# Edge gather and segment sums of a graph network: fourteen of a slot's 25 tiles with split products, their upper parts passed to VectorE through PSUM in four rounds

## The chip, the core and the metric

The kernel runs on one NeuronCore of one Trainium2 chip. TensorE (PE in the profile), VectorE (DVE), ScalarE (ACT) and GpSimd (POOL) each take their instructions in order and wait for one another by semaphores; SyncE (SP) issues loads. The metric is the device time of one launch in microseconds.

## The reference

12500 nodes with 16 features, 400000 edges sorted by target, 8 features per edge, three layers. `ew` is 8 x 256.

```python
h = relu(layernorm(x))
for i in range(3):
    W   = (edge_attr @ ew[i] + eb[i]).reshape(E, 16, 16)
    msg = einsum('ei,eio->eo', h[src], W)
    agg = segment_sum(msg, dst, num_segments=12500)
    h   = agg + h @ rw[i] + rb[i]
    h   = relu(batchnorm(h))            # layers 0 and 1; layer 2: relu(h)
return x + h @ pred_w + pred_b
```

## The kernel before

An edge's message is linear in its source row (16 numbers, D) and in the products of that row with the 8 edge features (128 numbers, FD). So the kernel sums, for a window of 112 target nodes, the 144 numbers (D + FD) of every edge, and applies the weights to the sums. The work is cut into **slots** of 3200 edges: 25 tiles of 128 edges, 125 slots to a layer, 375 in all. Slot k is `layer * G + b * SLOTS + u`; edge buffers go by u, of which there are five.

For each slot:

- **Source rows.** Sixteen tiles are fetched by POOL, one indirect DMA each (`gather`, L439, into `xg`). Nine are picked by one-hot products on PE (`pick`, L1035: eight matmuls a tile, four banks in turn), masked by DVE (`take_picks`, L631) and reduced (L636), the nine in two halves of five and four. The one-hots for it come from ACT (`compare_keys`, L879 and L883: sixteen instructions a slot).
- **Products.** DVE multiplies rows and features into `xp` (`multiply`, L586, one instruction of 25 x 128 elements); ACT copies the rows beside them (`copy_rows`, L894).
- **Split tiles.** For the first CUT = 7 tiles the 144 numbers are split into an upper part with short mantissa and the rest. DVE masks the bits (`cut_upper`, L655, `xp` to `xcut` in `cut_room`), ACT copies `xcut` into `xparts` (`copy_upper`, L843), DVE subtracts `xcut` from `xp` into `xparts` (`take_lower`, L663). PE then takes both parts in one matmul of 288 columns (L988); a tile that is not split takes two passes of 144 columns (L991, two records a tile).
- **Sums.** `sum_tiles` adds 25 tiles in PSUM, bank 0. ACT copies the lower sums (`copy_lower`, L838), DVE joins them (`join`, L670), PE transposes (L1001, L1002), ACT copies the result out (`copy_sums`, L847, L848), and every fourth slot PE applies the weights and DVE adds four windows to `agg` (`add`, L679).

All loops are unrolled; the order on each engine is the order in which the code is written. DVE's order in slot k: products of k, join of k-1, features of k+1, five picks of k+1 and their reduction, cut and subtraction of k, one-hots of the targets of k+1 (L579), four picks and their reduction, masks of k+2 (L617), and after every fourth slot the four additions. PE's order: nine picks of k+1 with the transposes of k-1 among them, then the sums of k. POOL may be up to about five slots ahead, since `xg`, `idx` and `ea` have five buffers. Between layers POOL waits for the new node table; before the first slot of a layer the nodes are split once (`split_nodes`, L594, L598, L599).

Of the kernel before, what the change touches and what calls it, by code (L numbers as in the profile page):

```python
# [5 lines left out]
P = 128  # L6
ALU = mybir.AluOpType
# [8 lines left out]
TILES = 25  # L16
# [7 lines left out]
CUT = 7  # L24
# [7 lines left out]
ROOM = 3  # L32
# [7 lines left out]
def gnn_kernel(nc, x, src, dst, edge_attr, edge_w, edge_b, root_w, root_b, gamma, beta, pred_w, pred_b, out):  # L40
# [33 lines left out]
    with ExitStack() as ctx:  # L74
# [6 lines left out]
        def sem(name):  # L81
# [6 lines left out]
        xp = [sb(f"xp{i}", [P, TILES, D + FD]) for i in range(PAIR)]  # L88
# [3 lines left out]
        cut_room = sb("cut_room", [P, ROOM, SUB * NODE_P])  # L92
        xcut = cut_room[:].rearrange("p a b -> p (a b)")[:, 0:CUT * (D + FD)].rearrange("p (a b) -> p a b", b=D + FD)
        xparts = sb("xparts", [P, CUT, 2, D + FD], F32R)
        xg = [sb(f"xg{u}", [P, TILES, D]) for u in range(SLOTS)]
        key = [sb(f"key{i}", [P, PICKED, P], I16) for i in range(KEYS)]
# [12 lines left out]
        nodes_raw, nodes_cut = (t[:].rearrange("p a b -> p (a b)")[:, 0:FOLD * SELW]  # L109
                                .rearrange("p (k f d) -> p k f d", k=FOLD, d=D) for t in xp)  # L110
# [5 lines left out]
        USED = max(PER * D, FOLD * SELW)  # L116
        assert FOLD == 1 << FOLD_BITS and USED + GP <= TILES * (D + FD) and G <= P
        assert GP <= HALF * SELW and PER * D <= HALF * SELW
        src_pick = (xp[0][:].rearrange("p a b -> p (a b)")[:, USED:USED + GP].bitcast(I32)
# [3 lines left out]
        key16 = key[KEYS - 1][0:G, :, :]  # L123

        assert N <= 1 << 15 and G * TILES <= TILES * (D + FD)
        dst_at = (xp[1][:].rearrange("p a b -> p (a b)")[:, 0:G * TILES]
                  .rearrange("p (g j) -> p g j", g=G))
# [4 lines left out]
        x_nm = xp[0][0:NODE_P, :, :].rearrange("p a b -> p (a b)")[:, 0:PER * D].rearrange("p (m d) -> p m d", d=D)  # L132

        stage = [cut_room[0:NODE_P, 0, u * SUB * D:(u + 1) * SUB * D].rearrange("p (a b) -> p a b", b=D)
                 for u in range(SLOTS)]
        hT = [sb(f"hT{u}", [D, SUB, NODE_P]) for u in range(SLOTS - ROOM)]
        hT += [cut_room[0:D, i, :].rearrange("d (a b) -> d a b", b=NODE_P) for i in range(ROOM)]
# [56 lines left out]
        p_zT, p_zxT = bank[1][:, 0:WIN], bank[1][0:D, WIN:2 * WIN]  # L194
# [58 lines left out]
        s_upper = sem("upper_parts_set")  # L253
        s_lower = sem("lower_parts_set")
# [158 lines left out]
        def _(pool):  # L413
# [39 lines left out]
        def _(dve):  # L453
# [95 lines left out]
            def segments_far(layer):  # L549
                with dve.Fori(0, G) as g:  # L550
# [7 lines left out]
                    products(xp[0], xp[0][:, :, 0:D], far_ea[:]).then_inc(s_fprod, 1)  # L558
# [24 lines left out]
            def products(buf, rows_of, features):  # L583
                xj = rows_of.unsqueeze(2).to_broadcast([P, TILES, F, D])
                ef = features.unsqueeze(3).to_broadcast([P, TILES, F, D])
                return nc.vector.tensor_tensor(  # L586
                    buf[:, :, D:D + FD].rearrange("p j (f d) -> p j f d", d=D), xj, ef, ALU.mult)
# [34 lines left out]
            def take_picks(layer, b, u, half):  # L622
# [16 lines left out]
            def multiply(layer, b, u):  # L639
# [4 lines left out]
                dve.wait_ge(s_gath[u], body * (16 * FETCHED) + 16 * FETCHED)  # L644

                dve.wait_ge(s_xg, k * 2 + 2)
                dve.wait_ge(s_seg, k + CREDIT - 1)
                products(xp[k % PAIR], xg[u][:], p_ea[k % PAIR]).then_inc(s_prod, 1)
# [46 lines left out]
            def segments(layer):  # L695
# [104 lines left out]
        def _(act):  # L800
# [87 lines left out]
            def copy_rows(layer, b, u):  # L888

                k = layer * G + b * SLOTS + u  # L890
                act.wait_ge(s_gath[u], (layer * BODIES + b) * (16 * FETCHED) + 16 * FETCHED)
                act.wait_ge(s_xg, k * 2 + 2)
                act.wait_ge(s_seg, k + CREDIT - 1)
                nc.scalar.activation(xp[k % PAIR][:, :, 0:D], xg[u][:], ACT.Copy).then_inc(s_xc, 1)  # L894

            def copy_segments(layer):
                for u, half in ((0, 0), (0, 1), (1, 0), (1, 1)):
                    compare_keys(layer, 0, u, half)
                for b, first, last in bodies(act):
                    for u in range(SLOTS):  # L900
                        k = layer * G + b * SLOTS + u
                        if not (first and u == 0):
                            copy_lower(k - 1)
                        copy_rows(layer, b, u)
                        if not (first and u == 0):
                            copy_sums(layer, b * SLOTS + u - 1)
                        copy_upper(k)
# [26 lines left out]
        def _(pe):  # L934
# [47 lines left out]
            def sum_tiles(products, onehots):  # L982


                for j in (*range(CUT - 1), *range(CUT, TILES), CUT - 1):
                    ends = dict(start=j == 0, stop=j == CUT - 1)
                    if j < CUT:
                        last = nc.tensor.matmul(p_parts, onehots[:, j, :],  # L988
                                                xparts[:, j, :, :].rearrange("p a b -> p (a b)"), **ends)
                    else:  # L990
                        nc.tensor.matmul(p_z, onehots[:, j, :].bitcast(F32), products[:, j, :], **ends)  # L991
# [19 lines left out]
            def segment_sums_far(layer):  # L1011
                with pe.Fori(0, G) as g:
                    pe.wait_ge(s_fprod, layer * G + g + 1)
                    apart(pe)
                    with pe.Fori(0, FAR) as w:
                        m = (layer * G + g) * FAR + w
                        pe.wait_ge(s_fhot, m + 1)
                        sum_tiles_far(xp[0], hot[0]).then_inc(s_fseg, 1)
# [34 lines left out]
            def segment_sums(layer):  # L1053
# [7 lines left out]
                for b, first, last in bodies(pe):  # L1061
                    for u in range(SLOTS):
                        k = layer * G + b * SLOTS + u
                        for t in range(PICKED):
# [3 lines left out]
                            if t == 3 and not (first and u == 0):  # L1068
                                transposes_of(k - 1)
                            if t == 5 and not (first and u == 0) and ends_quad(b * SLOTS + u - 1):  # L1070
# [63 lines left out]
```

## Time and profile before

| | us |
|---|---|
| median of three runs | 7962.0 (7961.26 to 7965.17) |
| the profiled execution, as timed | 7963.87 |
| its span in the profile | 7962.1 |
| PE busy | 7595.9 (95%) |
| DVE busy | 6860.3 (86%) |
| POOL busy | 5857.9 (74%) |
| ACT busy | 5045.9 (63%) |

The mean granted TensorE clock was 0.969 of full speed. An engine's busy share counts its instructions alone. An indirect DMA on POOL is busy for its own record only; the time in which POOL's sequencer prepares the next is put down as "issue". On DVE and ACT an instruction that depends on nothing recent starts about 0.08 us (DVE) or 0.09 us (ACT) before the record of the one ahead has ended, so that the step from start to start is that much shorter than a duration.

### The profile page before, as it was taken

The numbers are of one execution on the slowest core, as the hardware profiler recorded it, in microseconds if no ns is written. First come the engines' busy times: TensorE is split into PE (matmuls) and PEld (weight loads), VectorE is DVE, ScalarE is ACT, GpSimd is POOL, SyncE is SP. The second block draws the span as 40 slices with busy tenths as digits, with TensorE's granted clock in tenths as the row PEclk, the third lists the DMA queues.
The fourth block names the chain that finished last, engine by engine and source line by source line (L and its number), as shares of the span: only waits on it lengthen the run. The fifth ranks groups of instructions, "written<-read, shape, count | busy, mean of one in ns | idle before, by whom it ended". The sixth has DMA issues, their size and how long they took to land.

```text
span 7962.1 us, 122061 instructions
## 1 busy us (share of the span) xinstructions
PE 7595.9 (95%) x44926; PEld 7164.7 (90%) x44926; DVE 6860.3 (86%) x7407; ACT 5045.9 (63%) x8079; POOL 5857.9 (74%) x6010
## 2 busy tenths in 40 slices
PE   6999999999999899999999999989999999999998
PEld 4999999899999699999999989969999999999997
DVE  6999998888888799988888888879998888888885
ACT  5666666666666666666666666656666666666664
POOL 5777777777777577777777777757777777777774
PEclk8999999999999799999999999979999999999998
DMA  4111111111111111111111111111111111111110
GB/s 42 28 28 30 28 28 28 28 26 27 28 28 26 23 28 30 28 28 28 26 28 28 26 28 27 27 24 27 30 28 28 28 26 28 28 26 28 28 26 20
DMA packets 497076, 219.24 MB, mean 28 GB/s; under 512 B 303728, under 2 KB 447728, under 8 KB 496478
## 3 DMA queue, kind: packets, MB, share of 16 engines
q1 hardware_dynamic: 255300, 159.40, 8.0%
q0 software_dynamic: 192000, 49.54, 7.6%
q10 hardware_dynamic: 49178, 2.46, 0.7%
q8 instruction: 359, 5.88, 0.3%
q14 instruction: 239, 1.96, 0.1%
HBM read 207.43 MB, written 3.49 MB: 26 GB/s over the span
## 4 chain that ended last, share of the span: by engine, by line
POOL 67%; issue 21%; PE 9%; DVE 1%; ACT 0%; ACTq 0%; DMA 0%; POOLq 0%; DVEq 0%
POOL xg L439 67%; PE bank L1035 5%; PE bank L991 2%; PE bank L1093 1%; PE bank L1105 1%; PE bank L978 1%; PE bank L988 0%; ACTq L804 0%; ACT agg L819 0%; DMA node_table<-rows 0%; POOLq L304 0%; PE bank L1007 0%; PE bank L1008 0%; ACTq L805 0%; DVE xp L586 0%
## 5 line engine op out<-in xcount | busy, mean ns | idle before, releaser
L439 POOL DMA_INDIRECT xg<-node_table,idx x6000 | 5857.1, 976 | 2024.4 <-issue 1874.7
L1035 PE MATMUL bank<-nodes,low_hot 128*128 128x400 f32 x27000 | 5163.7, 349 | 76.4 <-DVE spread L631 57.3
L1035 PEld LDWEIGHTS bank<-nodes,low_hot 128*128 128x128 f32 x27000 | 4935.1, 190 | 221.2 <-DVE spread L631 122.5
L879 ACT ACTIVATE distance<-key,low_id 128x640 bf16<-128x640 int16 (+1 forms) x3000 | 2074.9, 762 | 107.5 <-ACT low_hot L883 72.9
L883 ACT ACTIVATE low_hot<-distance,one 128x640 fp32r<-128x640 bf16 (+1 forms) x3000 | 2070.3, 761 | 0.0
L631 DVE TENSOR_TENSOR spread<-mask,bank 128x400 f32<-128x400 uint8 x3375 | 1718.1, 563 | 212.3 <-PE bank L1035 212.0
L991 PE MATMUL bank<-xp,hot 128*112 128x144 f32 x13500 | 1719.2, 286 | 0.0
L586 DVE TENSOR_TENSOR xp<-xg,bank 128x3200 f32<-128x3200 f32 x375 | 1306.8, 3485 | 451.8 <-DMA xg<-node_table,idx 450.6
L991 PEld LDWEIGHTS bank<-xp,hot 128*112 128x112 f32 x13500 | 1682.1, 177 | 0.0
L843 ACT ACTIVATE xparts<-cut_room 128x1008 fp32r<-128x1008 f32 x375 | 393.5, 1049 | 1840.5 <-DVE cut_room L655 1840.5
L636 DVE TENSOR_REDUCE xg<-spread 128x80 f32<-128x2000 f32 x750 | 1520.9, 2028 | 25.8
L579 DVE TENSOR_TENSOR hot<-bank,dst_rel 128x2800 fp32r<-128x2800 f32 x375 | 1150.2, 3067 | 0.0
L847 ACT ACTIVATE zT<-bank 128x112 f32<-128x112 f32 x375 | 99.1, 264 | 729.1 <-PE bank L1002 722.7
L988 PE MATMUL bank<-xparts,hot 128*112 128x288 f32 x2625 | 506.7, 310 | 0.0
L663 DVE TENSOR_TENSOR xparts<-xp,cut_room 128x1008 fp32r<-128x1008 f32 x375 | 453.1, 1208 | 12.9
L988 PEld LDWEIGHTS bank<-xparts,hot 128*112 128x112 f32 x2625 | 396.9, 176 | 7.4 <-issue 4.4
L1001 PE MATMUL bank<-ident,z 112*128 112x112 f32 x375 | 107.0, 285 | 178.2 <-DVE z L670 176.5
L1001 PEld LDWEIGHTS bank<-ident,z 112*128 112x128 f32 x375 | 52.1, 139 | 232.1 <-DVE z L670 232.0
L655 DVE TENSOR_SCALAR cut_room<-xp 128x1008 int32<-128x1008 int32 x375 | 259.7, 693 | 0.0
L679 DVE TENSOR_TENSOR agg<-agg,bank 16x112 f32 x375 | 96.3, 257 | 141.8 <-DVE agg L679 128.0
L894 ACT ACTIVATE xp<-xg 128x400 f32<-128x400 f32 x375 | 199.0, 531 | 9.9 <-DMA xg<-node_table,idx 8.8
L670 DVE TENSOR_TENSOR z<-z_lower,bank 112x144 f32<-112x144 f32 x375 | 112.0, 299 | 93.5 <-ACT z_lower L838 93.5
(104 smaller groups left out, 1570.8 us busy)
## 6 DMA issues: line engine op xcount, KB each, us to landing
key<-edge_keys SPq DMA_DIRECT2D x375, 288.0 KB
xg<-node_table,idx POOLq DMA_INDIRECT x6000
ea<-in_edge_attr SPq DMA_DIRECT2D x375, 64.0 KB
ea<-in_edge_attr SPq DMA_DIRECT2D x375, 36.0 KB
idx<-in_src SPq DMA_DIRECT2D x375, 8.0 KB
node_table<-rows SPq DMA_DIRECT2D x3, 781.2 KB
xp<-node_table SPq DMA_DIRECT2D x9, 192.0 KB
xp<-in_x SPq DMA_DIRECT2D x2, 781.2 KB
```

The lines of the kernel that those rows point to most:

```text
L439: pool.indirect_dma_start(out=xg[u][:, j, :], out_offset=None, in_=table[:, :], in_offset=bass.IndirectOffsetOnAxis(ap=idx[u][:, j:j + 1], ...
L579: return nc.vector.tensor_tensor(buf[:], p_col.unsqueeze(1).to_broadcast([P, TILES, WIN]), rel.unsqueeze(2).to_broadcast([P, TILES, WIN]), ...
L586: return nc.vector.tensor_tensor(buf[:, :, D:D + FD].rearrange("p j (f d) -> p j f d", d=D), xj, ef, ALU.mult)
L631: nc.vector.tensor_tensor(spread[:, t - t0, :, :], mask[k % PAIR][:, t, :].unsqueeze(1).to_broadcast([P, D, FINE]), p_sel[t % BANKS].rearr ...
L636: nc.vector.tensor_reduce(xg[u % SLOTS][:, FETCHED + t0:FETCHED + t1, :], spread[:, 0:t1 - t0, :, :], AX_X, ALU.add).then_inc(s_xg, 1)
L663: nc.vector.tensor_tensor(xparts[:, :, 1, :], xp[k % PAIR][:, 0:CUT, :], xcut, ALU.subtract).then_inc(s_lower, 1)
L843: nc.scalar.activation(xparts[:, :, 0, :], xcut, ACT.Copy).then_inc(s_upper, 1)
L879: nc.scalar.activation(distance[f][:, 0:tiles.stop - tiles.start, :], key[u % KEYS][:, tiles, :], ACT.Abs, bias=low_id[:, f:f + 1]).then_i ...
L883: nc.scalar.activation(low_hot[:, f, tiles, :], distance[f][:, 0:tiles.stop - tiles.start, :], ACT.Relu, bias=one[:], scale=-1.0).then_inc ...
L988: last = nc.tensor.matmul(p_parts, onehots[:, j, :], xparts[:, j, :, :].rearrange("p a b -> p (a b)"), **ends)
L991: nc.tensor.matmul(p_z, onehots[:, j, :].bitcast(F32), products[:, j, :], **ends)
L1035: last = nc.tensor.matmul(p_sel[t % BANKS], low_hot[:, f, t, :], nodes[i][:, f, :, :].rearrange("p d f -> p (d f)"), start=(f, i) == (0, 1 ...
```

## The change

- CUT goes from 7 to 14. The buffer for products is one tensor, `xbig`: the 14 split tiles once (`xs`), the 11 whole tiles twice (`xw`, by the slot's parity).
- DVE multiplies in two instructions (`multiply_split` with 14 x 128 elements, `multiply_whole` with 11 x 128); `cut_upper` now stands between them and works on 2016 elements.
- `take_lower` becomes four rounds of 504 elements each. ACT, after copying all 2016 upper numbers to `xparts`, copies a quarter of them into `p_cut` (bank 1), DVE subtracts `p_cut` from `xbig` into `xparts`, and only then may ACT write the next quarter there. On DVE the rounds stand behind the first four picks of slot k+1.
- `copy_rows` is two copies on ACT. The transposes move from bank 1 to bank 0, and go behind pick 4 instead of 3; PE's sums wait until they have been copied out.
- `hT` has four buffers in `cut_room` instead of three; the sources of the picks are loaded into `key_all` at the start. The far path (`*_far`), which these inputs don't enter, uses `x_far`.

```diff
-CUT = 7
+CUT = 14
+ROUNDS = 4
...
+        xbig = sb("xbig", [P, CUTS + PAIR * WHOLES])
+        xs = xbig[:, 0:CUTS].rearrange("p (a b) -> p a b", b=WIDTH)
...
-        xparts = sb("xparts", [P, CUT, 2, D + FD], F32R)
+        xparts = sb("xparts", [P, 2, CUT, WIDTH], F32R)
...
+        p_cut = bank[1][:, 0:ROUND]
...
+                    if lower_of is not None and t < ROUNDS:
+                        take_lower(lower_of, t)
...
+            def multiply_split(layer, b, u):
...
+                if k:
+                    dve.wait_ge(s_lower, ROUNDS * k)
+                products(xs, xg[u][:, 0:CUT, :], p_ea[k % PAIR][:, 0:CUT, :]).then_inc(s_first_prod, 1)
...
-            def cut_upper(layer, b, u):
-
-                k = layer * G + b * SLOTS + u
-                dve.wait_ge(s_xc, k + 1)
-                dve.wait_ge(s_prod, k + (1 + CREDIT))
-                nc.vector.tensor_scalar(xcut.bitcast(I32), xp[k % PAIR][:, 0:CUT, :].bitcast(I32), -(1 << 12), None,
+                products(xw[k % PAIR], xg[u][:, CUT:TILES, :], p_ea[k % PAIR][:, CUT:TILES, :]).then_inc(s_prod, 1)
+
+            def cut_upper(k):
+
+                dve.wait_ge(s_xc, 2 * k + 1)
+                dve.wait_ge(s_first_prod, k + 1)
+                if k:
+                    dve.wait_ge(s_upper, k)
+                nc.vector.tensor_scalar(xcut.bitcast(I32), xbig[:, 0:CUTS].bitcast(I32), -(1 << 12), None,
                                         ALU.bitwise_and).then_inc(s_cut, 1)
...
+            def take_lower(k, r):
+
+                here = slice(r * ROUND, (r + 1) * ROUND)
+                lower = xparts[:, 1, :, :].rearrange("p a b -> p (a b)")
+                dve.wait_ge(s_round, ROUNDS * k + r + 1)
                 dve.wait_ge(s_seg, k + CREDIT)
-                nc.vector.tensor_tensor(xparts[:, :, 1, :], xp[k % PAIR][:, 0:CUT, :], xcut,
-                                        ALU.subtract).then_inc(s_lower, 1)
+                nc.vector.tensor_tensor(lower[:, here], xbig[:, here], p_cut, ALU.subtract).then_inc(s_lower, 1)
...
                 act.wait_ge(s_cut, k + 1)
-                nc.scalar.activation(xparts[:, :, 0, :], xcut, ACT.Copy).then_inc(s_upper, 1)
+                nc.scalar.activation(xparts[:, 0, :, :].rearrange("p a b -> p (a b)"), xcut, ACT.Copy)
+                for r in range(ROUNDS):
+                    if k + r:
+                        act.wait_ge(s_lower, ROUNDS * k + r)
+                    last = nc.scalar.activation(p_cut, xcut[:, r * ROUND:(r + 1) * ROUND], ACT.Copy)
+                    last.then_inc(s_round, 1)
+                act.wait_ge(s_round, ROUNDS * k + ROUNDS)
+                act.sem_inc(s_upper, 1)
...
-                        pe.wait_ge(s_xc, k + 1)
+                        pe.wait_ge(s_xc, 2 * k + 2)
...
-                        pe.wait_ge(s_lower, k + 1)
-                        sum_tiles(xp[k % PAIR], hot[k % PAIR]).then_inc(s_seg, 1)
+                        pe.wait_ge(s_lower, ROUNDS * k + ROUNDS)
+                        if k:
+                            pe.wait_ge(s_zT, k)
+                        sum_tiles(xw[k % PAIR], hot[k % PAIR]).then_inc(s_seg, 1)
```

DVE, one slot in the middle of a layer, before; L586 are the products, L631 the masked picks, L655 the cut, L663 the subtraction:

```order
L586 TENSOR_TENSOR xp<-xg,bank 128x25x128
L670 TENSOR_TENSOR z<-z_lower,bank 112x144
L693 COPY bank<-ea 128x200
L631 TENSOR_TENSOR spread<-mask,bank 128x400 x5
L636 TENSOR_REDUCE xg<-spread 128x80
L655 TENSOR_SCALAR cut_room<-xp 128x1008
L663 TENSOR_TENSOR xparts<-xp,cut_room 128x7x144
L579 TENSOR_TENSOR hot<-bank,dst_rel 128x2800
```

The same stretch of DVE now; L603 are the products, L648 the picks, L681 the cut, L690 the rounds of the subtraction:

```order
L603 TENSOR_TENSOR xbig<-xg,bank 128x14x128
L681 TENSOR_SCALAR cut_room<-xbig 128x2016
L603 TENSOR_TENSOR xbig<-xg,bank 128x11x128
L696 TENSOR_TENSOR z<-z_lower,bank 112x144
L719 COPY bank<-ea 128x200
L648 TENSOR_TENSOR spread<-mask,bank 128x400
L690 TENSOR_TENSOR xparts<-xbig,bank 128x504
L648 TENSOR_TENSOR spread<-mask,bank 128x400
L690 TENSOR_TENSOR xparts<-xbig,bank 128x504
L648 TENSOR_TENSOR spread<-mask,bank 128x400
```

The cut went ahead of the second part of the products, and the subtraction alternates with the picks (two more pairs, a fifth pick and the reduction follow).

ACT, from the copy of the lower sums to the next slot's comparison of keys, before; L838 is `copy_lower`, L894 `copy_rows`, L847 and L848 `copy_sums`, L843 `copy_upper`:

```order
L838 ACTIVATE z_lower<-bank 112x144
L894 ACTIVATE xp<-xg 128x25x16
L847 ACTIVATE zT<-bank 128x112
L848 ACTIVATE zxT<-bank 16x112
L843 ACTIVATE xparts<-cut_room 128x7x144
L879 ACTIVATE distance<-key,low_id 128x640 x4
```

The same stretch of ACT now:

```order
L930 ACTIVATE xbig<-xg 128x14x16
L867 ACTIVATE z_lower<-bank 112x144
L937 ACTIVATE xbig<-xg 128x11x16
L872 ACTIVATE xparts<-cut_room 128x2016
L876 ACTIVATE bank<-cut_room 128x504 x4
L883 ACTIVATE zT<-bank 128x112
L884 ACTIVATE zxT<-bank 16x112
L915 ACTIVATE distance<-key_all,low_id 128x640 x4
```

The copy of the rows is in two, the four copies to PSUM (L876) are new, and the copies of the transposed sums went behind them.

## Rows read from the trace of the kernel before

**Rows 1.** Page: the chain that ended last, and POOL's gathers among the groups

```profile
POOL 67%; issue 21%; PE 9%; DVE 1%; ACT 0%; ACTq 0%; DMA 0%; POOLq 0%; DVEq 0%
...
L439 POOL DMA_INDIRECT xg<-node_table,idx x6000 | 5857.1, 976 | 2024.4 <-issue 1874.7
```

**Rows 2.** Timeline (start us, us): each layer's first and last products, a layer's first gather

```profile
152.06 3.49 DVE L586 TENSOR_TENSOR xp<-xg,bank 128x3200 f32<-128x3200 f32 x1 [0.20 <-DVE xg L636]
...
2631.05 3.49 DVE L586 TENSOR_TENSOR xp<-xg,bank 128x3200 f32<-128x3200 f32 x1 [2.99 <-DMA xg<-node_table,idx]
...
2693.58 0.94 POOL L439 DMA_INDIRECT xg<-node_table,idx  x1 [63.96 <-DMA node_table<-rows]
...
2753.38 3.49 DVE L586 TENSOR_TENSOR xp<-xg,bank 128x3200 f32<-128x3200 f32 x1 [0.20 <-DVE xg L636]
...
5260.16 3.49 DVE L586 TENSOR_TENSOR xp<-xg,bank 128x3200 f32<-128x3200 f32 x1 [3.05 <-DMA xg<-node_table,idx]
...
5382.38 3.49 DVE L586 TENSOR_TENSOR xp<-xg,bank 128x3200 f32<-128x3200 f32 x1 [0.20 <-DVE xg L636]
...
7884.34 3.49 DVE L586 TENSOR_TENSOR xp<-xg,bank 128x3200 f32<-128x3200 f32 x1 [2.95 <-DMA xg<-node_table,idx]
```

**Rows 3.** Timeline of DVE: a slot early in the second layer, without additions

```profile
3020.89 3.48 DVE L586 TENSOR_TENSOR xp<-xg,bank 128x3200 f32<-128x3200 f32 x1
3025.16 0.30 DVE L670 TENSOR_TENSOR z<-z_lower,bank 112x144 f32<-112x144 f32 x1 [0.80 <-ACT z_lower L838]
...
3028.04 0.57 DVE L631 TENSOR_TENSOR spread<-mask,bank 128x400 f32<-128x400 uint8 x1 [0.38 <-PE bank L1035]
...
3030.80 0.68 DVE L655 TENSOR_SCALAR cut_room<-xp 128x1008 int32<-128x1008 int32 x1
3031.52 1.21 DVE L663 TENSOR_TENSOR xparts<-xp,cut_room 128x1008 fp32r<-128x1008 f32 x1
3032.64 3.07 DVE L579 TENSOR_TENSOR hot<-bank,dst_rel 128x2800 fp32r<-128x2800 f32 x1
...
3039.70 3.48 DVE L586 TENSOR_TENSOR xp<-xg,bank 128x3200 f32<-128x3200 f32 x1
```

**Rows 4.** Timeline of DVE: the end of a slot with the four additions

```profile
3000.02 0.39 DVE L617 TENSOR_TENSOR mask<-bank,fine 128x225 uint8<-128x225 f32 x1
...
3002.61 3.49 DVE L586 TENSOR_TENSOR xp<-xg,bank 128x3200 f32<-128x3200 f32 x1
```

**Rows 5.** Timeline: the products of a slot late in the first layer

```profile
2035.89 3.49 DVE L586 TENSOR_TENSOR xp<-xg,bank 128x3200 f32<-128x3200 f32 x1 [2.64 <-DMA xg<-node_table,idx]
```

**Rows 6.** Timeline, all engines: gathers beside the subtraction and the nodes' cut

```profile
2004.28 1.21 DVE L663 TENSOR_TENSOR xparts<-xp,cut_room 128x1008 fp32r<-128x1008 f32 x1
2004.76 1.55 POOL L439 DMA_INDIRECT xg<-node_table,idx  x1 [0.30 <-issue]
...
2728.55 1.41 POOL L439 DMA_INDIRECT xg<-node_table,idx  x1 [0.30 <-issue]
2728.85 0.99 DVE L594 TENSOR_SCALAR xp<-xp 128x1600 int32<-128x1600 int32 x1 [0.22 <-DVE agg L544]
```

**Rows 7.** Timeline of ACT in the slot of rows 3

```profile
3031.51 1.05 ACT L843 ACTIVATE xparts<-cut_room 128x1008 fp32r<-128x1008 f32 x1 [4.75 <-DVE cut_room L655]
...
3043.65 0.29 ACT L838 ACTIVATE z_lower<-bank 112x144 f32<-112x144 f32 x1
3043.84 0.53 ACT L894 ACTIVATE xp<-xg 128x400 f32<-128x400 f32 x1
```

**Rows 8.** Timeline of PE in the same slot: picks, sums, picks

```profile
3026.27 7.54 PE L1035 MATMUL bank<-nodes,low_hot 128*128 128x400 f32 x40
3033.65 0.95 PE L988 MATMUL bank<-xparts,hot 128*112 128x288 f32 x6
3034.44 4.57 PE L991 MATMUL bank<-xp,hot 128*112 128x144 f32 x36
...
3038.98 5.99 PE L1035 MATMUL bank<-nodes,low_hot 128*128 128x400 f32 x32
```

More of the change, by code:

```diff
@@ L31 @@
 NODE_P = 125
-ROOM = 3
+ROOM = 4
 SUB = 4
@@ L86, in gnn_kernel @@
         ea = [sb(f"ea{u}", [P, TILES, F]) for u in range(SLOTS)]
-        xp = [sb(f"xp{i}", [P, TILES, D + FD]) for i in range(PAIR)]
+        WIDTH = D + FD
+        CUTS, WHOLES = CUT * WIDTH, (TILES - CUT) * WIDTH
+        ROUND = CUTS // ROUNDS
+        assert CUT <= FETCHED and CUTS % ROUNDS == 0 and ROUND <= 512
+        xbig = sb("xbig", [P, CUTS + PAIR * WHOLES])
+        xs = xbig[:, 0:CUTS].rearrange("p (a b) -> p a b", b=WIDTH)
+        xw = [xbig[:, CUTS + i * WHOLES:CUTS + (i + 1) * WHOLES].rearrange("p (a b) -> p a b", b=WIDTH)
+              for i in range(PAIR)]
+        x_far = xbig[:, 0:CUTS + WHOLES].rearrange("p (a b) -> p a b", b=WIDTH)
         hot = [sb(f"hot{i}", [P, TILES, WIN], F32R) for i in range(PAIR)]
-        cut_room = sb("cut_room", [P, ROOM, SUB * NODE_P])
-        xcut = cut_room[:].rearrange("p a b -> p (a b)")[:, 0:CUT * (D + FD)].rearrange("p (a b) -> p a b", b=D + FD)
-        xparts = sb("xparts", [P, CUT, 2, D + FD], F32R)
+        cut_room = sb("cut_room", [P, CUTS])
+        xcut = cut_room[:]
+        assert ROOM * SUB * NODE_P <= CUTS
+        xparts = sb("xparts", [P, 2, CUT, WIDTH], F32R)
         xg = [sb(f"xg{u}", [P, TILES, D]) for u in range(SLOTS)]
-        key = [sb(f"key{i}", [P, PICKED, P], I16) for i in range(KEYS)]
+        key_all = sb("key_all", [P, KEYS, PICKED, P], I16)
+        key = [key_all[:, i, :, :] for i in range(KEYS)]
         low_hot = sb("low_hot", [P, FOLD, PICKED, P], F32R)
@@ L107, in gnn_kernel @@
         nodes = [sb(f"nodes{i}", [P, FOLD, D, FINE], F32R) for i in range(2)]
-        nodes_raw, nodes_cut = (t[:].rearrange("p a b -> p (a b)")[:, 0:FOLD * SELW]
-                                .rearrange("p (k f d) -> p k f d", k=FOLD, d=D) for t in xp)
+        NODES = FOLD * SELW
+        nodes_raw, nodes_cut = (xbig[:, i * NODES:(i + 1) * NODES].rearrange("p (k f d) -> p k f d", k=FOLD, d=D)
+                                for i in range(2))
         dst_rel = sb("dst_rel", [P, G, TILES], I16)
@@ L122, in gnn_kernel @@
         src_int = key_f.bitcast(I32)
[L123 to L127, printed above, removed]
+        key16 = key_all[0:G, KEYS - 1, :, :]
+        assert N <= 1 << 15 and USED + G * TILES <= CUTS + PAIR * WHOLES and 2 * NODES <= CUTS + PAIR * WHOLES
+        dst_at = xbig[:, USED:USED + G * TILES].rearrange("p (g j) -> p g j", g=G)
         agg = sb("agg", [D, N + WIN])
         rows = sb("rows", [NODE_P, PER, D])
-        x_nm = xp[0][0:NODE_P, :, :].rearrange("p a b -> p (a b)")[:, 0:PER * D].rearrange("p (m d) -> p m d", d=D)
-        stage = [cut_room[0:NODE_P, 0, u * SUB * D:(u + 1) * SUB * D].rearrange("p (a b) -> p a b", b=D)
+        x_nm = xbig[0:NODE_P, 0:PER * D].rearrange("p (m d) -> p m d", d=D)
+        stage = [cut_room[0:NODE_P, u * SUB * D:(u + 1) * SUB * D].rearrange("p (a b) -> p a b", b=D)
                  for u in range(SLOTS)]
         hT = [sb(f"hT{u}", [D, SUB, NODE_P]) for u in range(SLOTS - ROOM)]
-        hT += [cut_room[0:D, i, :].rearrange("d (a b) -> d a b", b=NODE_P) for i in range(ROOM)]
+        hT += [cut_room[0:D, i * CN:(i + 1) * CN].rearrange("d (a b) -> d a b", b=NODE_P) for i in range(ROOM)]
         w_all = sb("w_all", [P, L, D])
@@ L620, in set_masks, with take_picks @@
                     ALU.is_equal).then_inc(s_mask, 1)
-            def take_picks(layer, b, u, half):
+            def take_picks(layer, b, u, half, lower_of=None):
                 k = layer * G + b * SLOTS + u
@@ L980, in _, with sum_tiles @@
             root_products(0)
-            def sum_tiles(products, onehots):
+            def sum_tiles(wholes, onehots):
                 for j in (*range(CUT - 1), *range(CUT, TILES), CUT - 1):
@@ L988, in sum_tiles @@
                         last = nc.tensor.matmul(p_parts, onehots[:, j, :],
[L989 removed]
+                                                xparts[:, :, j, :], **ends)
                     else:
[L991 removed]
+                        nc.tensor.matmul(p_z, onehots[:, j, :].bitcast(F32), wholes[:, j - CUT, :], **ends)
                 return last
```

61 lines of the change are left out of this document (36 added, 25 removed).

## The prediction

> **What bounds the kernel now.** I read the chain of work that ended last first: 67% of the span is POOL's gathers and 21% is issue, the time between them [rows 1]. The reader should see that the end of a layer is set by the last gather, although POOL is busy only 74% and PE 95%. The timeline of the products agrees: the last products of each layer started after a wait of about 3 us for the gathered rows, and POOL's next gather 63.96 us after the previous one had ended, which puts that end at 2629.62, 1.4 us before the products [rows 2]. One gather takes 0.94 us and 0.30 of issue, so 16 take 20.0 us undisturbed. Over layer 1 POOL took (5260.16 - 1.4 - 2693.58) / 125 = 20.52 us for a slot [rows 2].
>
> POOL starts a layer 59.8 us ahead of DVE (2693.58 against 2753.38), and early in a layer the other engines are faster than POOL: a slot takes 3039.70 - 3020.89 = 18.81 us and DVE waits for no gather in it [rows 3]. Four additions add 3002.61 - 3000.02 = 2.59 us from masks to products where 0.30 is usual (0.39 less the overlap of 0.08), so 2.3 us every fourth slot [rows 4]. That is 18.81 + 2.3 / 4 = 19.4 us; the lead is used up after some 35 slots, and from then on DVE waits for POOL, 2.64 us in the slot shown [rows 5]. So DVE, ACT and PE have little room: anything that lifts the engines' own pace from 19.4 to over 20.5 makes them the bound.
>
> **DVE's own work in a slot.** I take the slot of [rows 3], 18.81 us, and remove its two waits, with the overlap that returns: 0.80 + 0.08 for the joined sums, 0.38 + 0.08 for PE. That leaves 17.47 us from start to start.
> - Products: one of 3.48 becomes two. 3200 elements at 0.96 GHz are 3.33 us, so the fixed part is 0.15. 1792 elements take 1.87 + 0.15 = 2.02, 1408 take 1.47 + 0.15 = 1.62. In steps: 3.40 goes; 2.05 (the cut waits for the result, so without overlap and with the 0.04 seen between L655 and L663) and 1.54 come.
> - Cut: 1008 elements in 0.68 are two a cycle (0.525) and 0.16; 2016 take 1.21. The next instruction doesn't depend on it: a step of 1.13 for the 0.72 of now.
> - Subtraction: the step of 1.12 (3031.52 to 3032.64) goes; four of 504 elements come, 0.525 + 0.15 = 0.675 each. That a source in PSUM costs no more is seen in L579, 2800 elements with a PSUM source in 3.07. Four steps of 0.59 = 2.37.
> - Sum: 17.47 - 3.40 - 0.72 - 1.12 + 2.05 + 1.13 + 1.54 + 2.37 = 19.32 us. The shorter slot of PE doesn't enter it.
>
> **The wait that the change adds.** There is one `p_cut`. ACT may write quarter r+1 only when DVE has subtracted quarter r, and DVE's next subtraction stands in its queue ahead of the next pick, so everything on DVE stands behind it. The trace shows no ACT copy into PSUM. By slope, 1008 elements in 1.05 and 400 in 0.53 give 0.2 fixed; from PSUM 144 elements take 0.29, 0.17 fixed [rows 7]. 504 elements are 0.42, so 0.59 to 0.63 by the nearest rows; I take 0.60, and 0.42 with no fixed part at all as the lower end. A semaphore between engines costs 0.03 (L655 ends at 3031.48, ACT's L843 starts at 3031.51). A round trip is 0.675 + 0.03 + 0.60 + 0.03 = 1.335 us. Between two subtractions DVE has work of 0.59 + 0.48 (a pick: 400 elements, 0.42 + 0.15 less overlap) = 1.07. So DVE waits 0.26 us three times. The first round is nearly met: the cut ends at 2.05 + 1.21 = 3.26 after the slot's start, ACT copies 2016 elements (1.68 + 0.21, less 0.09) until 5.1 and the quarter until 5.7, and DVE comes there after 2.05 + 1.13 + 1.54 + 0.22 + 0.27 + 0.48 = 5.69: 0.03. Together 0.82, and a slot of 19.32 + 0.82 = **20.14 us**; with additions 22.44.
>
> **What lies beside it.** ACT ends the rounds at 9.7, then transposed sums and the sixteen key instructions until about 21.3 (3043.65 - 3031.51 - 0.95 = 11.2 us for the keys), so the first copy of rows of the next slot ends near 21.6, which is 1.5 into it; the cut wants it at 2.05. That is cover of 0.5 us. PE: seven tiles go from two passes to one. The sums take 0.79 for six split tiles (3033.65 to 3034.44) and 4.3 for 18 whole ones, 0.13 and 0.24 a tile, so it saves 0.75 of the 18.8 us that PE's loop takes now [rows 8]. PE needs 18.0 and its new wait for the last subtraction (10.4 into the slot) comes before it is through with the picks (near 14). Costed at nothing, under DVE's 20.14. The added barrier on the transposed sums is met at 10.3 too.
>
> **POOL.** A gather that started while L663 held DVE took 1.55 instead of 0.94 and ended 0.82 after L663 did; one whose second half met the nodes' cut took 1.41 and ended 0.12 after it [rows 6]. So both subtraction and cut stop the gathers today, and that is POOL's 0.52 us over 20.0. The Trainium skill (SBUF — State Buffer, Who interferes with whom) says that a VectorE instruction with two SBUF inputs, or in a two-port mode, keeps GpSimd out of a shared port pair; the first half speaks for this change, the second against it, and it infers that two inputs leave descriptor generation alone, which [rows 6] contradict. The new subtraction has one SBUF input, as all of DVE's other instructions that don't show such a delay. The cut of 1.21 stays. The nodes' cut began 0.30 into its gather, ended at 1.29 and cost 0.47, its end less 0.82. By that a cut of 1.21 that begins in the first half of a gather costs 1.21 - 0.82 = 0.4 to 0.9; one that begins later reaches over the start of the next, 1.25 after this one's, and costs what is left of it there less 0.12, 0.4 to 1.1. About 0.7 on average, for a POOL slot of 20.7. POOL begins 59.8 us ahead, so it would bind only over (59.8 + 2566 - 1) / 125 = 21.0.
>
> **The sum.** A layer has 124 steps from first to last products, 30 of them with additions: 124 x 20.14 + 30 x 2.3 = 2566.4 us. Now they are 2479.0, 2506.8 and 2502.0, together 7487.7 [rows 2]. So +211.5. The last slot of a layer ends its rounds at 10.4 instead of 5.5, most of it under the messages of the quad before, some 1.5 us a layer: +5. On the profiled execution's 7963.9 that is 8180; the median is 1.9 lower, so **8178 us**, 2.7% slower.
>
> **Rivals.**
> - *POOL stays the bound and is freed* (faster). If the rounds cost DVE no wait, its slot is 19.32 + 2.3 x 30 / 124 = 19.88, under POOL's 20.0, and removing L663 shortens the gathers. With the least that the longer cut costs, 0.4: 20.4 x 125 = 2550 against the 5260.16 - 1.4 - 2693.58 = 2565 of layer 1 [rows 2], so about 3 x 15 = 45 us, 7917; with a cut that costs nothing 2500, so 195 less, 7767. It decides at a round trip of 1.07. Against it: the trip has 0.675 of subtraction and 0.42 of pure copying, 1.095 already.
> - *No fixed part in ACT's copy to PSUM*: 0.18 x 3 x 372 = 200 less, 7980, the edge of no change. The Trainium skill (ScalarE: Activation LUTs, Step-by-step: what each stage is for) says that ScalarE writes PSUM faster than SBUF, without a figure; no row here shows it, and it can only move the time toward this end.
> - *POOL binds behind the longer cut*, if the phase is always near the worst: 1.1 a slot, 21.1 x 125 = 2638, some 10 us a layer over DVE: 8210. With rounds of 0.65 besides, 8250.
> - *The cut loses its two elements a cycle* in the new buffer: +1.05 x 372 = 8570. Both operands are contiguous as before.
>
> **Chances.** Forecast (rounds of 0.52 to 0.66, which give 8090 to 8245) 0.80; freed POOL 0.05; free rounds 0.06, with two thirds of it within 0.2% of the time of now; POOL behind the cut 0.06; slow cut 0.03. The range from 8080 to 8250 holds the first and fourth. Under 0.2% (16 us) a measurement can't tell from no change: faster 0.05, within 0.04, slower 0.91.
>
> **What would show it.** Right: products at steps of 20.1 and 22.4 us from a layer's first to its last slot, with no wait for gathers; three waits of about 0.26 for ACT's quarter before L690; L876 near 0.60; gathers beside L690 undisturbed and one a slot lengthened by the cut. Wrong: waits for DMA before the products (then POOL's pace decides), L876 under 0.5, or a wait of the cut for the rows (ACT too full).

## The result and the profile after

The changed kernel takes 8206.4 us (median of 8, 8204.6 to 8207.4) against 7960.5 (median of 8, 7949.6 to 7965.6): a ratio of 1.031, 95% interval 1.0299 to 1.0321. It is slower by 246 us. The forecast was 8178 us, 216 over the 7962.0 of before.

The page of the changed kernel: busy times, and the groups that answer to those of [rows 1, 3, 7].

```profile
PE 7380.6 (90%) x42301; PEld 6887.0 (84%) x42301; DVE 7583.4 (92%) x8907; ACT 6247.8 (76%) x9954; POOL 5963.0 (73%) x6010
...
L455 POOL DMA_INDIRECT xg<-node_table,idx x6000 | 5962.2, 994 | 2120.7 <-issue 1862.8
...
L876 ACT ACTIVATE bank<-cut_room 128x504 f32<-128x504 f32 x1500 | 886.2, 591 | 838.7 <-DVE xparts L690 838.7
...
L690 DVE TENSOR_TENSOR xparts<-xbig,bank 128x504 fp32r<-128x504 f32 x1500 | 1018.8, 679 | 210.8 <-ACT bank L876 210.8
...
L681 DVE TENSOR_SCALAR cut_room<-xbig 128x2016 int32<-128x2016 int32 x375 | 453.8, 1210 | 38.8 <-ACT xbig L930 4.6
```

PE has 215 us less work and DVE 723 us more. POOL's gathers take 105 us more than before [rows 1], although the long subtraction that stopped them is gone. A quarter's copy to PSUM takes 0.591 us, and DVE idled 210.8 us before its subtractions, all of it for that copy. No wait for a gather stands before the products any more. The timeline gives the layers, beside [rows 2]:

```profile
2722.68 2.01 DVE L603 TENSOR_TENSOR xbig<-xg,bank 128x1792 f32<-128x1792 f32 x1
...
2789.68 0.94 POOL L455 DMA_INDIRECT xg<-node_table,idx  x1 [121.29 <-DMA node_table<-rows]
...
2849.63 2.01 DVE L603 TENSOR_TENSOR xbig<-xg,bank 128x1792 f32<-128x1792 f32 x1
...
5421.63 2.01 DVE L603 TENSOR_TENSOR xbig<-xg,bank 128x1792 f32<-128x1792 f32 x1
```

The second layer takes 2572.0 us from first to last products, where it took 2506.8 (the others likewise 2572, from 2479.0 and 2502.0). POOL stood idle for 121 us before its first gather for that layer (2789.68), twice the 64 of before: its last gather had ended 54 us before DVE began the layer's last slot, where it was 1.4 us before the change. I call this distance, from the end of a slot's sixteenth gather to its products, the lead of POOL. One slot in the middle of that layer on DVE (compare [rows 3]; L603 products, L681 the cut, L648 a pick, L690 a round of the subtraction):

```profile
3721.38 2.01 DVE L603 TENSOR_TENSOR xbig<-xg,bank 128x1792 f32<-128x1792 f32 x1
3723.48 1.21 DVE L681 TENSOR_SCALAR cut_room<-xbig 128x2016 int32<-128x2016 int32 x1
3724.61 1.61 DVE L603 TENSOR_TENSOR xbig<-xg,bank 128x1408 f32<-128x1408 f32 x1
...
3726.63 0.56 DVE L648 TENSOR_TENSOR spread<-mask,bank 128x400 f32<-128x400 uint8 x1
3727.13 0.68 DVE L690 TENSOR_TENSOR xparts<-xbig,bank 128x504 fp32r<-128x504 f32 x1
3727.72 0.56 DVE L648 TENSOR_TENSOR spread<-mask,bank 128x400 f32<-128x400 uint8 x1
3728.47 0.68 DVE L690 TENSOR_TENSOR xparts<-xbig,bank 128x504 fp32r<-128x504 f32 x1 [0.18 <-ACT bank L876]
...
3741.55 2.01 DVE L603 TENSOR_TENSOR xbig<-xg,bank 128x1792 f32<-128x1792 f32 x1
```

The slot takes 20.17 us. From one subtraction to the next are 1.34 us, and 0.18 of it shows as idle; the pick's end would have overlapped with the next instruction by 0.08, so each of the three trips costs 0.26. The same slot on ACT, beside [rows 7] (L872 copies all upper parts, L876 a quarter, L930 the next slot's rows):

```profile
3724.73 1.89 ACT L872 ACTIVATE xparts<-cut_room 128x2016 fp32r<-128x2016 f32 x1 [1.25 <-DVE cut_room L681]
3726.52 0.57 ACT L876 ACTIVATE bank<-cut_room 128x504 f32<-128x504 f32 x1
3727.84 0.59 ACT L876 ACTIVATE bank<-cut_room 128x504 f32<-128x504 f32 x1 [0.75 <-DVE xparts L690]
...
3742.77 0.39 ACT L930 ACTIVATE xbig<-xg 128x224 f32<-128x224 f32 x1 [0.17 <-ACT low_hot L919]
```

ACT waits 0.75 us for DVE in each trip, DVE 0.18 for ACT. The copy of the rows ends at 3743.16, 0.5 us before the cut of that slot.

POOL in the same slot (compare [rows 6]):

```profile
3722.43 0.94 POOL L455 DMA_INDIRECT xg<-node_table,idx  x1 [0.30 <-issue]
3723.68 1.83 POOL L455 DMA_INDIRECT xg<-node_table,idx  x1 [0.30 <-issue]
3725.82 0.94 POOL L455 DMA_INDIRECT xg<-node_table,idx  x1 [0.30 <-issue]
```

One gather a slot is held by the cut, by 0.89 us here. Over the whole trace each of the 366 cuts that run beside gathers holds exactly one, by 0.76 us on average, and of the 724 gathers that start while L690 runs none takes longer than 0.96 us. In the second layer the lead is 36 us and stays there from the twentieth slot to the last.

### The profile page after: what moved, and what is told of

It reads as the page before. It is cut to its first block and busy times, and to the rows that moved or that the text cites. A ratio compares the mean times of both kernels' runs of the same rounds, so it can differ in the third digit from the quotient of the medians.

```text
span 8203.1 us, 122434 instructions
## 1 busy us (share of the span) xinstructions
PE 7380.6 (90%) x42301; PEld 6887.0 (84%) x42301; DVE 7583.4 (92%) x8907; ACT 6247.8 (76%) x9954; POOL 5963.0 (73%) x6010
## 5 line engine op out<-in xcount | busy, mean ns | idle before, releaser
L455 POOL DMA_INDIRECT xg<-node_table,idx x6000 | 5962.2, 994 | 2120.7 <-issue 1862.8
L915 ACT ACTIVATE distance<-key_all,low_id 128x640 bf16<-128x640 int16 (+1 forms) x3000 | 2075.1, 762 | 110.4 <-ACT low_hot L919 74.8
L648 DVE TENSOR_TENSOR spread<-mask,bank 128x400 f32<-128x400 uint8 x3375 | 1807.1, 562 | 24.4 <-PE bank L1079 24.1
L655 DVE TENSOR_REDUCE xg<-spread 128x80 f32<-128x2000 f32 x750 | 1520.8, 2028 | 25.8
L876 ACT ACTIVATE bank<-cut_room 128x504 f32<-128x504 f32 x1500 | 886.2, 591 | 838.7 <-DVE xparts L690 838.7
L603 DVE TENSOR_TENSOR xbig<-xg,bank 128x1792 f32<-128x1792 f32 x750 | 1358.1, 1811 | 0.5 <-issue 0.5
L872 ACT ACTIVATE xparts<-cut_room 128x2016 fp32r<-128x2016 f32 x375 | 707.5, 1887 | 694.7 <-DVE cut_room L681 694.7
L690 DVE TENSOR_TENSOR xparts<-xbig,bank 128x504 fp32r<-128x504 f32 x1500 | 1018.8, 679 | 210.8 <-ACT bank L876 210.8
L1035 PE MATMUL bank<-xbig,hot 128*112 128x144 f32 x8250 | 1073.4, 286 | 0.0
L1035 PEld LDWEIGHTS bank<-xbig,hot 128*112 128x112 f32 x8250 | 1036.1, 177 | 0.0
L1032 PE MATMUL bank<-xparts,hot 128*112 128x288 f32 x5250 | 856.6, 302 | 0.0
L1032 PEld LDWEIGHTS bank<-xparts,hot 128*112 128x112 f32 x5250 | 747.0, 175 | 7.7 <-issue 4.4
L681 DVE TENSOR_SCALAR cut_room<-xbig 128x2016 int32<-128x2016 int32 x375 | 453.8, 1210 | 38.8 <-ACT xbig L930 4.6
L930 ACT ACTIVATE xbig<-xg 128x224 f32<-128x224 f32 x375 | 146.9, 392 | 66.7 <-ACT low_hot L919 65.7
```

Of the source, the lines that this page charges most:

```text
L455: pool.indirect_dma_start(out=xg[u][:, j, :], out_offset=None, in_=table[:, :], in_offset=bass.IndirectOffsetOnAxis(ap=idx[u][:, j:j + 1], ...
L603: return nc.vector.tensor_tensor(buf[:, :, D:D + FD].rearrange("p j (f d) -> p j f d", d=D), xj, ef, ALU.mult)
L648: nc.vector.tensor_tensor(spread[:, t - t0, :, :], mask[k % PAIR][:, t, :].unsqueeze(1).to_broadcast([P, D, FINE]), p_sel[t % BANKS].rearr ...
L655: nc.vector.tensor_reduce(xg[u % SLOTS][:, FETCHED + t0:FETCHED + t1, :], spread[:, 0:t1 - t0, :, :], AX_X, ALU.add).then_inc(s_xg, 1)
L690: nc.vector.tensor_tensor(lower[:, here], xbig[:, here], p_cut, ALU.subtract).then_inc(s_lower, 1)
L876: last = nc.scalar.activation(p_cut, xcut[:, r * ROUND:(r + 1) * ROUND], ACT.Copy)
```

## The experiments

My theory at this point: the pace is DVE's own work of 19.3 us in a slot, plus 0.8 us of trips to ACT and back; POOL, which bound before, no longer matters. The rivals: POOL still binds behind the longer cut, or PE or ACT sets 20.17.

### Leaving out one gather, after and before

```diff
+GOT = FETCHED - 1
...
-                        for j in range(FETCHED):
+                        for j in range(GOT):
```

> The changed kernel with 15 gathers for a slot instead of 16 (the sixteenth tile of each slot keeps zeros, so that its edges are left out). Theory (DVE and its waits for ACT set the pace, POOL does not bind any more): slots stay at 20.17 and 22.45 us, 8195 to 8215 us. Rival (POOL, stopped by the longer cut, still sets the pace): 1.25 us a slot go, 7740 to 7800.

> The kernel before with the same gather left out. Theory (POOL binds two thirds of every layer before): POOL needs 18.75 us and its delays for a slot, so that the engines' own pace of 18.81 (21.1 with additions) holds through the layer: 124 slots in 2390 us, 7640 us (7600 to 7690). Rival (POOL only seems to bind, another engine is as slow): 7930 or more.

Each ran twice. The changed kernel took 8209.5 us with 15 gathers, as with 16 (ratio to the kernel before 1.031, interval 1.029 to 1.033), and its slot is the same (L606 are its products):

```profile
3723.35 2.01 DVE L606 TENSOR_TENSOR xbig<-xg,bank 128x1792 f32<-128x1792 f32 x1
...
3743.52 2.01 DVE L606 TENSOR_TENSOR xbig<-xg,bank 128x1792 f32<-128x1792 f32 x1
```

The kernel before fell to 7626.4 us, ratio 0.958 (0.956 to 0.960). In the latter the early pace of [rows 3] now holds late in a layer too (timeline of its DVE, L589 are the products):

```profile
4714.86 3.48 DVE L589 TENSOR_TENSOR xp<-xg,bank 128x3200 f32<-128x3200 f32 x1
...
4733.67 3.48 DVE L589 TENSOR_TENSOR xp<-xg,bank 128x3200 f32<-128x3200 f32 x1
```

No product of either run waits for a gather. So POOL was the bound before and isn't after. The change moved the bound.

### The four subtractions from SBUF, without the trips

```diff
-                dve.wait_ge(s_round, ROUNDS * k + r + 1)
+                dve.wait_ge(s_cut, k + 1)
...
-                nc.vector.tensor_tensor(lower[:, here], xbig[:, here], p_cut, ALU.subtract).then_inc(s_lower, 1)
+                nc.vector.tensor_tensor(lower[:, here], xbig[:, here], xcut[:, here], ALU.subtract).then_inc(s_lower, 1)
```

ACT's four copies to PSUM go with it.

> The changed kernel with 14 split tiles, but the four rounds of subtraction read the upper parts from SBUF (cut_room) as before, and ACT's four copies to PSUM are gone. Theory (a subtraction with two SBUF inputs stops gathers that want to start): DVE's waits for ACT go, early slots take 19.4 us, but POOL is stopped by the cut and by up to four subtractions, over 21 us a slot, and binds: 8250 to 8400 us. Rival (only the cut stops POOL; two SBUF inputs do not): as e2, 8035.

It took 8072.1 us, ratio 1.0135 (1.0118 to 1.0152): less than the theory's range, and 37 us over the rival's 8035. Its DVE in the second layer:

```profile
3708.00 2.01 DVE L603 TENSOR_TENSOR xbig<-xg,bank 128x1792 f32<-128x1792 f32 x1
...
3713.72 0.68 DVE L690 TENSOR_TENSOR xparts<-xbig,cut_room 128x504 fp32r<-128x504 f32 x1
3714.31 0.56 DVE L648 TENSOR_TENSOR spread<-mask,bank 128x400 f32<-128x400 uint8 x1
3714.79 0.67 DVE L690 TENSOR_TENSOR xparts<-xbig,cut_room 128x504 fp32r<-128x504 f32 x1
...
3727.34 2.01 DVE L603 TENSOR_TENSOR xbig<-xg,bank 128x1792 f32<-128x1792 f32 x1
```

Subtractions follow at 1.07 us instead of 1.34, the slot takes 19.34 us instead of 20.17: the trips cost 0.83 us a slot, and what is left is DVE's own work (19.32 by the forecast's sum). That half of the theory stands. The other half, how hard four short subtractions from SBUF hit POOL, was too dark: its gathers sum to the same as the changed kernel's, 5962.4 us. Of the 292 us in this sum by which they are longer than undisturbed ones, 226 stand beside the cut and 55 beside the subtractions. POOL binds in the later part of each layer here, at 20.8 us a slot: the lead is down to 1.5 us by the sixtieth to eightieth slot. The way through PSUM that was to spare POOL thus costs 134 us at 14 tiles.

### A longer trip

```diff
+                    nc.scalar.activation(idle_copy[r][:], xcut[:, 0:120], ACT.Copy)
                     last = nc.scalar.activation(p_cut, xcut[:, r * ROUND:(r + 1) * ROUND], ACT.Copy)
```

> The changed kernel with one more ACT copy of 120 numbers (into a tensor of its own) before each of the four copies to PSUM, which makes ACT's part of each trip 0.2 us longer. Theory (three trips and nearly the whole first one stand in DVE's chain): 4 x 0.2 = 0.8 us a slot, 8500 us (8460 to 8540). Rival (DVE's own work or PE sets 20.17 and the trips are mostly covered): under 8280.

It took 8507.0 us (two runs), ratio 1.0687 (1.0665 to 1.0708). On its DVE (L604 products, L691 subtraction):

```profile
3704.52 2.01 DVE L604 TENSOR_TENSOR xbig<-xg,bank 128x1792 f32<-128x1792 f32 x1
...
3711.99 0.68 DVE L691 TENSOR_TENSOR xparts<-xbig,bank 128x504 fp32r<-128x504 f32 x1 [0.37 <-ACT bank L878]
...
3713.53 0.68 DVE L691 TENSOR_TENSOR xparts<-xbig,bank 128x504 fp32r<-128x504 f32 x1 [0.37 <-ACT bank L878]
...
3725.46 2.01 DVE L604 TENSOR_TENSOR xbig<-xg,bank 128x1792 f32<-128x1792 f32 x1
```

The three waits went from 0.18 to 0.37, the first subtraction starts 0.19 later in the slot too, and the slot went from 20.17 to 20.94: all four trips stand in the slot at full price, 300 us for 0.2 us of ACT four times.

### The rounds spread over more of DVE's work

```diff
-                    if lower_of is not None and t < ROUNDS:
-                        take_lower(lower_of, t)
+                    if lower_of is not None and t in (0, 2, 4):
+                        take_lower(lower_of, t // 2)
...
                                         spread[:, 0:t1 - t0, :, :], AX_X, ALU.add).then_inc(s_xg, 1)
+                if lower_of is not None:
+                    take_lower(lower_of, 3)
```

> The changed kernel with the rounds spread on DVE: behind picks 0, 2 and 4 and behind the reduction that follows. Theory: DVE never waits for a quarter, which gives back 0.8 us; but ACT ends its rounds some 0.6 us later, and the sixteen key instructions and the copy of the next rows behind them put the next cut at 2.1 + 20.3 us, so the slot stays at 20.2 to 20.4 us with DVE's wait moved to before the cut, and only slots after additions gain: 8150 to 8250 us. Rival 1 (ACT has room): 19.4 us, then POOL binds as in e6: 8040 to 8080. Rival 2 (the waits were no cost): 8206 with unchanged slots and no wait before the cut.

It took 8132.8 us, ratio 1.0216 (1.0199 to 1.0233), 17 us under the theory's range: the slots behind additions gain more than I had put in (19.23 us instead of 20.16), the others stay at 20.13 to 20.20. Its DVE:

```profile
3708.44 2.01 DVE L603 TENSOR_TENSOR xbig<-xg,bank 128x1792 f32<-128x1792 f32 x1
3711.43 1.21 DVE L683 TENSOR_SCALAR cut_room<-xbig 128x2016 int32<-128x2016 int32 x1 [0.99 <-ACT xbig L932]
...
3728.57 2.01 DVE L603 TENSOR_TENSOR xbig<-xg,bank 128x1792 f32<-128x1792 f32 x1
```

The waits before the subtractions are gone (15 of 1500 are left), and the 0.99 us stand before the cut instead, for ACT's copy of the rows, which is queued behind the sixteen key instructions. From the start of the cut to the end of its last quarter ACT needs 8.07 us here and 7.64 in the changed kernel, so that its own round without the change of order would be 20.13 - 0.43 = 19.70 us: ACT is next in line, 0.5 us behind DVE, as its row in the changed kernel says.

### Two buffers for the quarters, which needed a bank of the picks

```diff
-BANKS = 4
+BANKS = 3
...
-        p_cut = bank[1][:, 0:ROUND]
+        p_cut = [bank[i][:, 0:ROUND] for i in (1, 6)]
```

The first of the two runs has only the first line of this.

> The changed kernel with three instead of four PSUM banks for the picks, as a control for e2. Theory (DVE's serial chain with the waits for ACT's quarters sets the pace): PE has about 1 us of slack in a slot, so slots stay at 20.17 and 22.45 us and the time at 8206 us (8195 to 8220). Rival (PE is close behind and its bank credits matter): slots get longer, 8250 us or more.

> As e1, and the freed bank is a second p_cut: ACT writes quarter r+1 while DVE subtracts quarter r. Theory: the three waits of 0.18 us before L690 go, early slots take 19.4 us (21.7 with additions); then POOL, which the cut of 1.21 us still stops once a slot for 0.6 us, becomes the bound as its lead of 60 us is used up, and the time is 8035 us (8000 to 8070), still slower than before. Rival 1 (something else than the quarters sets 20.17): 8206. Rival 2 (POOL is freed when the subtraction leaves the shared path and the cut costs it little): 7770 to 7920.

Three banks alone took 9095 us (1.142, interval 1.139 to 1.144), and with the second buffer 8671 (1.089, 1.087 to 1.091). Both expectations failed, for a reason of their own. PE and a wait of ACT in the run with three banks:

```profile
3713.19 2.39 PE L1079 MATMUL bank<-nodes,low_hot 128*128 128x400 f32 x8 [1.39 <-DVE spread L648]
...
ACT distance L915 <- PE bank L1079: 131.9, 39, 14.1
```

The first is the last pick of a slot. With three banks it needs the bank of pick 5, which DVE takes only behind the target one-hots (3.07 us), so that PE's sums and ACT's comparison of keys wait behind it. In the next two slots this wait is 3.1 us. I had counted how early the first picks come and not which take frees the last pick's bank. The granted TensorE clock was lower as well, 0.919 and 0.946 in the two runs against 0.965 in the changed kernel, and how much of the 889 us of three banks is this wait, and how much slower work on PE, is not separated. The time of the pair says nothing clean on the second buffer. Its rows do: subtractions follow at 1.07 us, and 9 of 1500 wait.

```profile
3715.36 0.68 DVE L690 TENSOR_TENSOR xparts<-xbig,bank 128x504 fp32r<-128x504 f32 x1
3715.95 0.56 DVE L648 TENSOR_TENSOR spread<-mask,bank 128x400 f32<-128x400 uint8 x1
3716.43 0.67 DVE L690 TENSOR_TENSOR xparts<-xbig,bank 128x504 fp32r<-128x504 f32 x1
```

So a second buffer takes the waits away as the reading from SBUF does; what it would give in time, with four banks for the picks, is not shown.

### Fewer split tiles

`CUT` and `ROUNDS` of the changed kernel, nothing else (and `cut_room` kept as large as `hT` needs):

```diff
-CUT = 14
-ROUNDS = 4
+CUT = 7
+ROUNDS = 2
```

> The changed kernel with seven split tiles as before, and two rounds of 504 elements through PSUM. Theory: DVE's chain is 17.7 us with one wait of 0.26, so the engines' pace is that of before (PE's 18.8 plus additions, 19.3), and POOL binds; the subtraction no longer stops it, the cut of 0.68 us costs it 0.3 to 0.45 a slot instead of 0.52 to 0.7 with the subtraction: 7900 us (7840 to 7950), faster than both. Rival (passing the upper parts through PSUM costs by itself, whatever the number of tiles): 7990 or more.

> As e3 (seven split tiles, two rounds), but the two subtractions read the upper parts from SBUF and ACT copies nothing to PSUM. Theory (four such subtractions of 504 elements lengthened gathers by 46 us in e6, with POOL binding in about half of each layer; two of them cost half of it and a little more where POOL binds longer): 7895 us (7880 to 7930), so that the way through PSUM is worth 0.1 to 0.6% at seven tiles. Rival (the single long subtraction of before and two short ones stop POOL alike): 7960.

> The changed kernel with five split tiles and two rounds of 360 elements. Theory (with seven tiles POOL binds in e3, and what it loses is the length of the cut): the cut falls from 0.69 to 0.54 us, POOL's delays from about 0.25 to 0.15 us a slot, PE needs 0.22 us more a slot and stays under POOL's 20.0: 7850 us (7835 to 7870). Rival (PE is the bound by now): 7900 or more.

> The changed kernel with three split tiles and one round of 432 elements. Theory: a cut of 0.38 us costs POOL under 0.1 us a slot; PE needs 19.7 us a slot with additions, just under POOL's 20.0: 7840 us (7820 to 7870). Rival (PE's 0.43 us more a slot make it the bound, or lower its clock): 7900 or more.

| split tiles, rounds | us | ratio to before | interval |
|---|---|---|---|
| 14, four | 8206.4 | 1.031 | 1.0299 to 1.0321 |
| 7, two, from SBUF | 7937.0 | 0.9969 | 0.9958 to 0.9981 |
| 7, two | 7876.0 | 0.9892 | 0.9876 to 0.9909 |
| 5, two | 7804.3 | 0.9803 | 0.9786 to 0.9819 |
| 3, one | 7794.5 | 0.9788 | 0.9772 to 0.9805 |

POOL's gathers in the pages of these four, in the order of the table; before they took 976 ns each [rows 1]:

```profile
L454 POOL DMA_INDIRECT xg<-node_table,idx x6000 | 5825.7, 971 | 2026.1 <-issue 1874.3
```

```profile
L454 POOL DMA_INDIRECT xg<-node_table,idx x6000 | 5761.8, 960 | 2027.7 <-issue 1873.4
```

```profile
L454 POOL DMA_INDIRECT xg<-node_table,idx x6000 | 5693.0, 949 | 2027.5 <-issue 1871.3
```

```profile
L454 POOL DMA_INDIRECT xg<-node_table,idx x6000 | 5683.0, 947 | 2028.9 <-issue 1870.8
```

The interval of each ratio is clear of one. Seven tiles through PSUM came 24 us under its expectation and inside its range. From the kernel before to seven tiles through PSUM the gathers lose 95 us and the time 88 (7964.3 beside that run); from seven to five tiles 69 and 72. While POOL binds, time follows the sum of the gathers. Between two runs with seven tiles that differ only in where the subtraction reads its second operand, the way through PSUM gives 61 us (0.8%), about the 64 that the gathers lose; that is more than the 0.1 to 0.6% that I had expected, and 7937 is 7 us outside the range given. In the trace, 219 of the 221 gathers that start while a subtraction from SBUF runs are lengthened, and none of the 442 that start while one with a PSUM source runs. The last step, to three tiles, saves little: the undisturbed gather of 0.94 is nearly reached. With three tiles the lead also lasts for 80 or more of a layer's 125 slots, since the engines' own pace is 19.6 us a slot, close to POOL's 20.0; PE is busy for all of the 1000 us from 3000 on. Five and three tiles came out 46 us below what I expected, both outside their ranges. A part of it is that I had put POOL's remaining loss too high (0.15 us a slot with five tiles, where the trace has 0.09); the rest is open. The version with three tiles beats both kernels, by 2.1% and 5.0%.

## Why the prediction was right

- **The bound now.** Right: the run with one gather less shows that POOL held two thirds of each layer, and that the engines' own pace was 18.81 us in a slot and 21.1 with additions. Over a layer it is 2384 / 124 = 19.2, since a slot behind additions takes 18.3; the prediction had 19.4.
- **DVE's own work, 19.32.** Right: 19.34 in the run without trips. The terms too: products 2.01 and 1.61 (forecast 2.02 and 1.62), cut 1.21 (1.21), subtraction 0.679 (0.675). The cut starts 0.10 behind the first products' end, not 0.04.
- **The trips, 0.82.** Right: 0.83, the difference of the slots with and without them. L876 is 0.591 (forecast 0.60, from rows of ACT's that don't write PSUM), and the three waits are 0.26 each. Slots of 20.17 and 22.45 stood against 20.14 and 22.44. The rule that ScalarE writes PSUM faster than SBUF (the Trainium skill, ScalarE: Activation LUTs, Step-by-step: what each stage is for) is borne out in direction only: ACT's copies into SBUF of 2016 and 176 elements (1.89 and 0.34 us) give 0.42 for 504 elements and 0.2 fixed, and 0.591 less 0.42 leaves 0.17.
- **ACT and PE beside it.** Right in the changed kernel: ACT's slack of 0.5 us stands in its own rows, and the run with the rounds spread agrees. PE's busy time fell by 215 us, 0.57 us a slot where 0.75 had been forecast, and it bought nothing.
- **POOL.** Right that it wouldn't bind: a cut of 1.21 us costs a gather 0.89 in the slot shown and 0.76 on average, where 0.7 had been forecast. Its 5962.2 us of gathers are 0.80 us a slot over undisturbed ones. The limit of 21.0 us a slot was not reached. In the second layer POOL takes 2596 us for 125 slots, 20.8 each. It takes as long in the run with the rounds spread, where DVE is faster and the lead falls from 38 to 9 us.
- **The sum.** The layers grew by 227.9 us, not 211.5. The first slot of a layer takes 21.6 us instead of 20.1, three slots in each hundred 0.35 more, the rest is 0.03 a slot. Outside the layers 13 us came instead of 5, and here a step was wrong. I had put the end of a layer's last slot under the messages of the quad before. But these wait for the transposed sums, and `copy_sums` stands behind the quarters on ACT (ACT and PE in the last slot of the first layer, which began at 2722.68):

```profile
2732.52 0.26 ACT L883 ACTIVATE zT<-bank 128x112 f32<-128x112 f32 x1
...
2732.97 1.67 PE L1051 MATMUL bank<-zT,w_now 128*16 128x448 f32 x2 [4.55 <-ACT zxT L884]
```

  The messages start 10.3 us into the slot, where they started at 4.9 before, and the sums behind them end 4.6, 5.5 and 3.8 us later in the three layers. I had read the move of `copy_sums` in ACT's order and priced it in the middle of a layer only, where it is covered.
- **The rivals.** Freed POOL: refuted for 14 tiles. With seven and fewer, where the cut is shorter and DVE has room, the time does follow POOL's gathers. Its point of decision was the right question: whether DVE's slot stays under POOL's 20.0. Free rounds, a slow cut and a binding POOL are ruled out by L876's 0.591, by the cut's 1.21 and by the run with one gather less.

## What to carry to other kernels

Before taking load off a shared resource, ask what pace the next engine holds and how much of it the change uses up: here the subtraction's stops of POOL, 0.4 us a slot, went at a price of 2.7 us on DVE, which had 1.1 us of room, and the longer cut put 0.8 us of stops in the place of the 0.5 of before. A single buffer handed to and fro between two engines costs the round trip less the work that stands between two uses, each time: here 1.34 - 1.08 = 0.26 us. Count the trip before counting the copies. And where a change has a size in it, try the small end first: the same code with 3 of 25 tiles split is 5.0% faster than with 14.

## What the runs showed of the hardware

- A VectorE subtraction with both operands in SBUF delays an indirect DMA that GpSimd starts meanwhile: the gather then ends 0.82 us after the subtraction, which is 0.61 us late in [rows 6] and 0.6 to 0.7 in all 213 such cases of the kernel before. The 158 gathers there that start in the last 0.2 us of the subtraction are not lengthened. With one operand in PSUM no gather was delayed (724 starts in the changed kernel). The Trainium skill (SBUF — State Buffer, Who interferes with whom) infers that two SBUF inputs leave descriptor generation alone; these runs say otherwise, by 61 us between the two kernels with seven tiles.
- The cut, a VectorE instruction with one SBUF input (2016 elements in 1.21 us), stops the gathers in either of two ways. Where it begins in the first half of a gather, that gather ends 0.12 us after the cut (183 cases in the changed kernel). Where it begins later, that gather is not touched and the next one ends 0.82 us after the cut (183 cases).
- Four subtractions of 504 elements from SBUF, with a pick between each two, hurt GpSimd much less than I expected. In that trace a gather starts in 370 of the 1500, and nearly all of these starts lie 0.1 us into the subtraction (109, each gather 0.42 us longer) or 0.5 us into it (259, each 0.04 longer). The gathers follow the cut's end at steps of 1.25 us, so that they meet the subtractions behind it at the same few places in every slot.
- In the changed kernel POOL waits for nothing and is not the bound, yet it keeps DVE's pace through a whole layer (lead constant, at 55 us in the first layer, 36 and 37 in the others). Each cut stops it once a slot, and the gathers go on at a fixed time behind the cut's end. That this is what ties the two together is argued from the rows, not shown.
